# Two PSUM banks instead of three for u*B, and a bank of its own for a tile's turned x, in a decoder layer with a state-space scan and a mixture of experts

**Profiler page.** The page is one execution under the profiler, slowest core; times in us unless marked ns, Lnnn a source line. Parts: engine busy times, 40 slices in busy tenths (PEclk is TensorE's granted clock), DMA queues, the critical chain, the costliest instruction groups (busy, mean ns, idle before and its releaser), DMA issues.

```text
span 4358.2 us, 89597 instructions
## 1 busy us (share of the span) xinstructions
PE 3886.1 (89%) x24432; PEld 2889.3 (66%) x24432; DVE 3288.9 (75%) x4286; ACT 3164.2 (73%) x5570; POOL 2882.9 (66%) x2357
## 2 busy tenths in 40 slices
PE   7888999988999899998999889998999989999764
PEld 4665677765777567766677657775577756776521
DVE  6996499975998669975899749996599866997412
ACT  6995499945998379964899449993599837996310
POOL 5995199933998259961899529993399825997100
PEclk9999899989999899998999899998999989999797
DMA  4111044421443234440344314442144312443053
GB/s 136 53 53 61 31 135 148 149 77 56 149 145 125 64 101 147 148 130 25 128 146 145 109 36 141 145 142 76 61 145 146 127 60 94 150 148 119 24 198 135
DMA packets 181985, 480.58 MB, mean 110 GB/s; under 512 B 23056, under 2 KB 25872, under 8 KB 165264
## 3 DMA queue, kind: packets, MB, share of 16 engines
q1 hardware_dynamic: 169360, 435.86, 30.7%
q0 software_dynamic: 12416, 42.21, 2.9%
HBM read 407.67 MB, written 61.93 MB: 108 GB/s over the span
## 4 chain that ended last, share of the span: by engine, by line
PE 36%; ACT 27%; issue 20%; DVE 9%; POOL 4%; ACTq 1%; DVEq 0%; POOLq 0%; DMA 0%; SPq 0%
ACT v_tok L847 12%; PE ps L454 11%; ACT dA L807 9%; PE ps L488 5%; DVE hs L1139 5%; PE ps L562 4%; POOL hC L1330 4%; PE ps L551 4%; PE ps L471 3%; PE ps L708 3%; PE ps L698 1%; PE ps L463 1%; ACT hT L779 1%; ACT hs L908 1%; PE ps L672 1%
## 5 line engine op out<-in xcount | busy, mean ns | idle before, releaser
L1330 POOL TENSOR_TENSOR hC<-hs,c_bc 128x512 f32<-128x512 f32 x2048 | 2552.7, 1296 | 220.3 <-DVE hs L1139 177.3
L1139 DVE TENSOR_TENSOR_SCAN hs<-dA,ps 128x512 f32<-128x512 f32 x2048 | 2373.7, 1206 | 198.4 <-PE ps L562 155.8
L847 ACT ACTIVATE v_tok<-x1T,b_tok 128x512 f32<-128x512 f32 x2048 | 1403.1, 710 | 60.3 <-PE ps L562 44.6
L807 ACT ACTIVATE dA<-dtT,a_neg 128x508 f32<-128x508 f32 x2048 | 1425.2, 709 | 16.2 <-DVE hs L1139 11.5
L551 PE MATMUL ps<-ident,hC 128*128 128x128 f32 x8192 | 1245.6, 275 | 46.5 <-POOL hC L1330 11.9
L562 PE MATMUL ps<-ident,v_tok 128*128 128x128 f32 x8192 | 1242.6, 274 | 22.8 <-ACT v_tok L847 14.3
L562 PEld LDWEIGHTS ps<-ident,v_tok 128*128 128x128 f32 x8192 | 976.2, 141 | 400.1 <-issue 277.4
L551 PEld LDWEIGHTS ps<-ident,hC 128*128 128x128 f32 x8192 | 943.0, 140 | 120.4 <-POOL hC L1330 115.7
L471 PE MATMUL ps<-w_gu,x2T 128*128 128x512 f32 x1216 | 642.2, 629 | 19.3 <-ACT x2T L784 11.2
L1346 POOL TENSOR_TENSOR v_tok<-alibi,negm 128x2048 f32<-128x2048 f32 x32 | 144.4, 4513 | 414.8 <-DVE hs L1193 346.6
L488 PE MATMUL ps<-w_down,hT 128*128 128x512 f32 x608 | 317.1, 614 | 82.5 <-ACT hT L779 82.4
(11 more groups left out here) (156 smaller groups left out, 3177.3 us busy)
## 6 DMA issues: line engine op xcount, KB each, us to landing
c_bc<-c_dram SPq DMA_DIRECT2D x512, 256.0 KB, 3.3
w_gu<-in_gu SPq DMA_DIRECT2D x128, 1024.0 KB, 7.0
w_down<-in_down SPq DMA_DIRECT2D x128, 512.0 KB, 3.8
xg<-xs_dram SPq DMA_DIRECT2D x120, 260.0 KB, 3.7
ys_dram<-pbc SPq DMA_DIRECT2D x120, 256.0 KB, 3.4
x_raw<-in_x SPq DMA_DIRECT2D x8, 1024.0 KB, 6.3
dA<-in_ctx SPq DMA_DIRECT2D x8, 1024.0 KB, 5.3
uT<-k_one SPq DMA_DIRECT2D x128, 64.0 KB, 2.0
```

Source lines behind the costliest of these rows:

```text
L807: act_fn(dA[:, c, :, 1:P], dtT[:, c, :].rearrange("p (b t) -> p b t", b=GB)[:, :, 1:P], ACT.Exp, scale=a_neg[:, c, bass.ds(n, 1)]).then_in ...
L847: act_fn(v_tok[:, slot, b, :], u_tok[:, b, :], ACT.Copy, scale=b_tok[:, b, bass.ds(n, 1)]).then_inc(v_act, 1)
L1139: v.tensor_tensor_scan(hs[:, c, :], dA[:, c, :, :].rearrange("p b t -> p (b t)"), bank(4 + (DC * j + c) % 3), 0.0, ALU.mult, ALU.add).then ...
L1330: g_.tensor_tensor(hC[:, c, :], hs[:, c, :], c_bc[:, j % AHEAD, :], ALU.mult).then_inc(hc_done, 1)
```

**Starting point.**

- median of three runs: 4361.53 us
- the profiled execution, its own time: 4359.92 us
- its span: 4358.2 us
- TensorE matmul, busy: 3886.1 us (89%)
- VectorE, busy: 3288.9 us (75%)
- ScalarE, busy: 3164.2 us (73%)
- GpSimd, busy: 2882.9 us (66%)
- the chain that ended last: TensorE 36%, ScalarE 27%, issue 20%, VectorE 9%, GpSimd 4%

**Task.**

```python
# x: 32 sequences of 128 tokens, 512 channels; 64 states per channel
def step(h, inp):                                    # layer 1: the scan over tokens
    dt, b, xt, c = inp
    dA = jnp.exp(dt[:, :, None] * A)
    h = dA * h + dt[:, :, None] * b[:, None, :] * xt[:, :, None]
    y = jnp.einsum('bdn,bn->bd', h, c)
    return (h, y)
...                                                  # layer 2: cross attention
logits = x @ router_w                                # layer 3: 8 experts, each token takes 2
top_val, top_idx = jax.lax.top_k(logits, K)
xin = probs.T[:, :, None] * x[None]
gu = jnp.einsum('etd,edf->etf', xin, gate_up_w)
gate, up = jnp.split(gu, 2, axis=-1)
h = jax.nn.silu(gate) * up
expert_out = jnp.einsum('eti,eid->etd', h, down_w)
```

**Modification.** Turned u*B uses banks 4 and 5. TensorE may turn slot s once the scan of slot s-2 is done (before: s-3). Bank 6 holds the turned x of a tile; TensorE turns it in slot 0 (before: in slot 1, in bank 7), VectorE copies it to SBUF behind the scan of slot 0 (before: ScalarE, slot 5). The rest of the tile's work moves to earlier slots.

```diff
 def turn_rows(g, r, q):
-    pe.wait_ge(d_taken, t + g + 1)
     for c in range(DC):
-        tr = nc.tensor.transpose(bank(7)[:, c * P:(c + 1) * P], xg[:, q, c * P:(c + 1) * P], ident[:, :])
+        tr = nc.tensor.transpose(bank(6)[:, c * P:(c + 1) * P], xg[:, q, c * P:(c + 1) * P], ident[:, :])
...
 def tile_gu(g, r, q, first, last):
     if first == 0:
         pe.wait_ge(xT_done, g * TILES + r * TPR + q + 1)
+        pe.wait_ge(d_taken, g * (TILES + 1) + r * TPR + q + 1)
...
 def tile_slot(g, r, q, s):                      # TensorE
-    if s == 1:
+    if s == 0:
         turn_rows(g, r, q)
-    elif 5 <= s < 9:
-        tile_gu(g, r, q, s - 5, s - 4)
-    elif s == 12:
+    elif 3 <= s < 7:
+        tile_gu(g, r, q, s - 3, s - 2)
+    elif s == 11:
         turn_h(g * UNITS + GB + r * TPR + q, 7)
-    elif s >= 14:
-        tile_down(g, r, q, s - 14, s - 13)
+    elif s in (13, 14):
+        tile_down(g, r, q, s - 13, s - 12)
...
 def turn_v(i, n, j, c):
-    k_bank = 4 + (DC * j + c) % 3
-    pe.wait_ge(scan_done, DC * (i * NS + n) + c + 2)
+    k_bank = 4 + c % 2
+    pe.wait_ge(scan_done, DC * (i * NS + n) + c + 3)
...
 def tile_slot(g, r, q, s):                      # ScalarE
-    if s == 5:
-        copy_x(t, q)
-    if s == 12:
+    if s == 10:
         act.wait_ge(ph_done, t + 1)
         tanh(u, 7, p_half[:, 0:1])
-    if s == 15:
+    if s == 13:
         copy_h(u, 7)
...
 def tile_slot(g, r, q, s):                      # VectorE
-    if s == 6:
+    if s == 0:
+        dve.wait_ge(xt_ready, t + 1)
+        v.tensor_copy(xT[q], bank(6).rearrange("p (k t) -> p k t", k=DC)).then_inc(xT_done, 1)
+    if s == 5:
         dve.wait_ge(p_picked, t + 1)
         v.tensor_reduce(p_half[:, :], p_own[:, :], AX.X, ALU.add).then_inc(ph_done, 1)
-    if s == 10:
+    if s == 8:
         dve.wait_ge(ph_done, t + 1)
         glu(u, 7, p_half[:, 0:1])
-    if s == 15:
+    if s == 14:
         dve.wait_ge(ys_out, 16 * (t + 1))
         dve.wait_ge(d_ready, u + 2)
         v.tensor_copy(yo[:, :], bank(7)).then_inc(d_taken, 1)
...
     v.tensor_tensor_scan(hs[:, c, :], dA[:, c, :, :].rearrange("p b t -> p (b t)"),
-                         bank(4 + (DC * j + c) % 3), 0.0, ALU.mult, ALU.add).then_inc(scan_done, 1)
+                         bank(4 + c % 2), 0.0, ALU.mult, ALU.add).then_inc(scan_done, 1)
```

More of the change, by code:

```diff
@@ L780, in copy_h @@
                        ACT.Copy).then_inc(hT_done, 1)
-            def copy_x(t, q):
-                act.wait_ge(xt_ready, t + 1)
-                act_fn(xT[q], bank(7).rearrange("p (k t) -> p k t", k=DC), ACT.Copy).then_inc(xT_done, 1)
             def tile_slot(g, r, q, s):
                 t, u = g * TILES + r * TPR + q, g * UNITS + GB + r * TPR + q
-                if s == 5:
-                    copy_x(t, q)
-                if s == 12:
+                if s == 10:
                     act.wait_ge(ph_done, t + 1)
                     tanh(u, 7, p_half[:, 0:1])
-                if s == 15:
+                if s == 13:
                     copy_h(u, 7)
```

**Effect.** Run time went up by 5.4%.

| | before | after |
|---|---|---|
| median of four runs | 4360.25 us | 4597.1 us (4586.39 to 4605.41) |
| ratio, 95% interval | | 1.0544 [1.0513, 1.0575] |
| the profiled execution's span | 4358.2 us | 4602.7 us |
| GpSimd's first instruction behind the first group's scan, which has no tiles beside it | 380.7 us | 381.2 us |
| one tile beside a scan, from the pick of its probabilities to the next tile's, mean of 14 in the second group | 21.5 us | 23.8 us |

What follows compares the result with a forecast made beforehand. It took tile slots beside scans to be bound by TensorE and VectorE in turn; 4361.5 + 126 (1.2 us a tile over 105 tiles) + 5 for seven heads gave about 4490 us, 4405 to 4555 us 8 times in 10.

Steps and rivals of the forecast that it cites:

- The slots are bound by TensorE and VectorE in turn, and the third bank is TensorE's lead into the gate-and-up stretch; without it each tile loses 0.7 us: Gate-and-up and down slots beside scans: with two banks TensorE's turns start 0.8 us later, 0.7 us a tile reaching the scans.
- the sum: Tiles beside scans: 0.7 + 0.7 - 0.2 = 1.2 us a tile, 126 us over 105 tiles, plus 5 us for seven heads.
- The copy on VectorE costs 0.7 us a tile: Light slots, where VectorE ran without a gap: the copy of x moved there adds 0.7 us a tile.
- The earlier slots only take waits away; credit 0.2 us: Tile slots: TensorE's wait for hT, 82.4 us or 0.7 us a tile, goes; little reaches VectorE, so 0.2 us is credited.
- The tail may give a few microseconds back: Last 15 tiles, which run alone: may give a few microseconds back.
- The other side: Tiles: if ScalarE sets the pace, its freed copy and the hT wait save some 0.6 us each, 4300 us; faster 0.12.
- 27% of the chain that ended last: ScalarE's share of the chain that ended last, given as the strongest ground for a faster kernel at 4300 us.

**Why the prediction was right in its direction and wrong in its size.**

The measured times in one table (us, medians; the kernel before 4360 to 4363):

| | three banks | two banks |
|---|---|---|
| old slots, copy of x on ScalarE | 4361 (before) | 4434 |
| old slots, copy on VectorE | 4355 | 4489 |
| new slots, copy on VectorE, gate behind the scan of slot 9 | 4364 | 4476 |
| new slots, copy on VectorE, gate behind the scan of slot 8 | 4423 | 4597 (the change) |

In the two-bank kernels of the new slots x is turned in bank 6, in all others in bank 7.

The main cause: the new slots put VectorE's gate in front of the end of its tanh, and with two banks for u*B TensorE can be only one slot ahead of VectorE's scan, so little of a wait or of added work on either of them is made up for later. The largest part was the gate in slot 8: moving that one instruction pair a slot back took 121 us off the changed kernel (4597 to 4476), and 60 us with three banks (4423 to 4364). The bank itself cost 72 us (4434 alone). The copy of x on VectorE cost nothing with three banks (4355) and 55 us with two. Step by step from 4362 us: 72 for the bank, 55 for the copy, -13 for the new slots with the gate a slot later, 121 for the gate in slot 8, which is 4597. Bringing the third bank back while keeping the copy on VectorE and all slots but that of x's turn and copy, which went to bank 7 and slot 1, gave back 174 us (4597 to 4423).

Point by point:

- *The slots are bound by TensorE and VectorE in turn, and the third bank is TensorE's lead into the gate-and-up stretch; without it each tile loses 0.7 us.* Right. Two banks alone made a tile 0.65 us longer and the kernel 72 us, and the scans' wait for the turns of u*B grew from 155.8 to 226.3 us. (The 155.8 us belong to the 105 tiles beside scans and not to 120, so they are 1.5 us a tile and not 1.3; nothing in the sum came from that.)
- *The copy on VectorE costs 0.7 us a tile.* A little too large in the kernel that was changed, where it measured 0.59 us and 55 us in all; and wrong as a price of the copy as such, for with three banks it filled time in which VectorE would have waited (the scans' wait for u*B fell from 155.8 to 101.2 us, and the time by 0.15%). VectorE's unbroken run of scans in the light slots did not show that its time there was scarce: it had idle time left in the next stretch.
- *The earlier slots only take waits away; credit 0.2 us.* This step failed, and the miss is its size: the gate cost 121 us that the sum put at nothing, and the rest of the sum was 14 us too high, so the forecast was 107 us too low. The step looked at the waits that the old slots had, not at those that the new ones make. The change keeps the distance of tanh and gate (slots 10 and 8, before 12 and 10), but not what ScalarE meets on its way there. There the scaling of u in slot 9 waits for TensorE's turn of slot 7. With the products in slots 3 to 6 that turn comes behind all four, ScalarE starts the scaling 1.50 us late and has 2.46 us of other work before the tanh, and VectorE stands 0.62 to 0.77 us in front of its gate in every tile. This chain is read from the timeline; that the gate's slot costs what it does is shown by moving it, but no run moved the products or the tanh back alone. Before, with the products in slots 5 to 8, that turn stood behind two of the four, ScalarE did not wait for it, and the tanh ended at 836.34, 0.80 us ahead of the gate at 837.14. And the credit itself was empty: TensorE's wait for hT went from 82.4 to 13.2 us, but so it did with two banks and the old slots, at 4434 us; with the gate a slot later, the new slots gave 13 us with two banks (4489 to 4476) and -9 us with three (4355 to 4364), and of the 13 at most 7 were gained beside the scans, where a tile went from 22.74 to 22.68 us.
- *A fall of TensorE's clock* was not in the sum at all. Behind the late gate TensorE, whose lead is one slot, idles 1.7 us, and in two or three of a group's 15 tiles, 19 of 105, its granted clock is then near half for about 3.5 us, 1.2 GHz where it had 2.4, which makes the tile 1.4 us longer, some 27 us in all. In the kernel with the gate a slot later, where that idle time is 0.72 us, no tile of any group was long, and with three banks, where it is 0.77 us, neither. The Trainium skill, "TensorE: Matmul & The Clock Gate", section "A second HAM failure mode: psum-queue depth-cycling", says of a kernel that went through PSUM banks in turn that short, frequent idle times between groups of matmuls let the clock swing between its two levels. This trace agrees, with a granted clock of 0.54 behind an idle time of 1.7 us. By that rule such a cost is to be looked for where a change makes TensorE wait briefly and often; it would have been a term on the slower side.
- *The tail may give a few microseconds back.* It gave 14 us: 187.4 to 173.6 us for the last 15 tiles, and 173.6 us too with the gate a slot later. Where x stayed in bank 7 the tail took 181 to 195 us. That x has a bank of its own, so that TensorE can turn the next tile's x while bank 7 is in use, fits this; it was not tried alone. With two banks and the copy on VectorE it took 195.0 us in bank 7 with the old slots and 173.6 us in bank 6 with the new.
- *The other side: ScalarE sets the pace, and its freed copy makes the kernel faster.* Its 27% of the chain that ended last was no limit: with the copy, 0.57 us a tile, taken from it and given to VectorE, the kernel was 0.15% faster (0.9985 [0.9972, 0.9998]) and a tile 0.05 us shorter, though ScalarE had been busy for 98% of a tile.

What the prediction did sum up, a bank and a copy at 1.2 us a tile, is the changed kernel with its gate a slot later, at 22.68 us a tile against 21.5, and 4476 us: near the forecast 4490, but for a kernel that was not the one in question; the 14 us between the two are as much as the tail became shorter.

**What to carry to other kernels.**

A buffer between two engines is worth more than its own loss shows: here that loss cost 72 us by itself, but it also made a copy count that was free with the buffer (55 us in place of 0) and doubled the price of a late gate (121 us in place of 60, of which the falls of the clock are some 27). So price a change that takes a buffer and adds work together. When work is moved to earlier slots, follow each engine's own program between the moved pieces and ask which wait inside it now stands behind the moved work; equal distances in slots do not keep equal distances in time. And an engine that never pauses in one stretch still has time to spare if it waits in the next and the buffers between can carry it over.

**What was not expected of the hardware.**

TensorE's granted clock fell to half behind an idle time of only 1.7 us, with busy stretches on either side, and not every time: in the second group after the change, 3 of 14 tiles were 24.93 to 24.98 us long and the others 23.4 to 23.6 us. The long ones came four tiles apart in every group, at 1, 5 and 9 in three of them, and 19 of 105 in all. One tile without a fall, in the timeline and in windows:

```profile
657.95 0.66 PE L562 MATMUL ps<-ident,v_tok 128*128 128x128 f32 x4 [1.69 <-DVE hs L1136]
```

```profile
655.00:657.90 2.90, 1.25 (x10) 0.85 (x8) 2.15 (x5) 2.63 (x5) 1.68 (x2) 1.00 0.16 57
657.90:660.00 2.10, 2.05 (x18) 1.94 (x18) 2.10 (x2) 1.98 (x4) 1.95 (x2) 1.00 0.94 322
```

The idle time is the same, 1.69 us, and the clock stays at 1.00. What decides which of them brings the fall is open; that it takes the idle time is shown only in that the two kernels that shortened it (the gate a slot later, 0.72 us; three banks for u*B, 0.77 us) had no long tile in any group.
